# One mixer stage: the row products move into the convolutions' PSUM buffer

## The chip, the cores and the metric

The kernel runs on one core of a Trainium2 chip. Its time is the device time of one execution in microseconds (us). Before the change it is 8252.89 us, the median of three runs from 8251.84 to 8252.9. The core's engines run side by side, each through its own queue in order: TensorE (PE, with its weight loads PEld), VectorE (DVE), ScalarE (ACT), GpSimd (POOL) and SyncE (SP), which here only issues DMA transfers. They are ordered among one another by semaphores alone.

## The reference

64 images of 128 channels and 32 x 32 pixels go through a binarised convolution block with a residual, and then, as 65536 tokens of 128 channels, through a graph attention that gates four experts, again with a residual. Cut to what matters:

```python
def _ln_c(v, eps=1e-06):   # over the channels of one pixel
def _ln_t(v, eps=1e-05):   # over the channels of one token
...
x = x + _L0_conv_ref(_ln_c(x), ...)     # sign(x+b11) -> 3x3 conv with signs of w1 -> bn -> +x -> prelu
                                        # -> sign -> 1x1 conv with signs of w2 -> bn -> + -> prelu
t = _to_tokens(x)                       # (64, 128, 32, 32) -> tokens of 128 channels
t = t + _L0_ffn_ref(_ln_t(t), ...)      # per token: h = x_flat @ W_gat (16 columns) and, per head,
                                        # a_src, a_dst; softmax over 524288 edges; top 2 of 4 experts
x = _from_tokens(t, x)
```

The change lies in the first half and in the first product of the second: for each image the block's output (xm) is normalised per token (tn), and tn is multiplied with W_gat and eight further columns (ROW = 24 columns in all: the "row products").

## The kernel before

The program is a sequence of stages. The first one, mixer, works through the 64 images, and everything after it (a sort of the edges, the attention, the experts) begins once it has ended. Only the mixer is touched.

An image lies in SBUF as 128 channels (partitions) x 1024 pixels. The mixer is a software pipeline by hand: in round k each engine runs body(k), which does one step for each of several images, k to k - 5 (there(k, lag) says whether image k - lag exists). So the order of the instructions on every engine is fixed by the order of the lines in its body. rounds() unrolls the first 8 rounds and the last 7 or more; in between a loop of the engines runs six rounds at a time. after(engine, S[name], n) makes an engine wait until `name` has been signalled for n images.

Three PSUM buffers carry the work: ln1_ps (two images), conv_ps (one image, 128 x 1024) and ln2_ps (one image). In round k:

- conv_ps: TensorE does the 3x3 convolution of image k - 2 into it (L236, 18 matmuls), VectorE reads it as z1 (L334) and makes neg1 (L338); later TensorE does the 1x1 convolution of image k - 3 into it (L255), which VectorE reads as z2 (L350).
- ln2_ps: TensorE turns xm of image k - 4 into it (L265 calls turned(), L225; signal xT2). VectorE takes its moments (moments(), L312 and L319), ScalarE the deviation sd2 (L380), VectorE 1/sd2 and the shift (L325, L327), ScalarE the normalised xt2 (L385, eight ACTIVATEs). In the next round TensorE turns xt2 back into ln2_ps (L245), VectorE copies it to tn (L343), TensorE multiplies tn with the 24 columns into the front of ln2_ps (L260, signal rows), and ScalarE copies these products out to agg and rw (L407, L408, signal rw). Only then may the next xm be turned into the buffer: before L265 stands a wait for rw.
- ln1_ps does the same for the first normalisation: xT1 (L249), moments, sd1, xt1 (L385), back by L242, sg1 and xn (L397, L401).

ScalarE also makes sg2 (L392) and neg2 (L416, from z2); POOL makes out1 (L198), xs (L203) and xm (L208).

A name in a row may stand for two things, since numbers are left out: m_z is z1 or z2, m_sg is sg1 or sg2, m_xt is xt1 or xt2, m_neg is neg1 or neg2, m_out is out1 or out2.

Of the kernel before, what the change touches and what calls it, by code (L numbers as in the profile page):

```python
# [24 lines left out]
ACT = mybir.ActivationFunctionType  # L25
AX = mybir.AxisListType

P = 128
# [18 lines left out]
ROW = 24  # L47
# [15 lines left out]
def need(eng, sem, count):  # L63

    if isinstance(count, int) and count <= 0:
        return
    eng.wait_ge(sem, count)
# [24 lines left out]
def mixer(nc, io, tables):  # L92
# [6 lines left out]
    BLK = PIX // P  # L99
# [7 lines left out]
    xmid_d, norm_d, rows_d, agg = tables["xmid"], tables["norm"], tables["rows"], tables["agg"]  # L107
    with ExitStack() as ctx:
# [14 lines left out]
        wg = sb("wg", [P, ROW]); att = sb("att", [P, 32]); wtmp = sb("wtmp", [P, 32])  # L123
# [13 lines left out]
        def there(k, lag):  # L137

            return not isinstance(k, int) or 0 <= k - lag < IMAGES
        def after(eng, sem, images):  # L140

            need(eng, sem, min(images, IMAGES) if isinstance(images, int) else images)
        def stored(at, turn, lag):

            return 16 * ((at - lag) // 2) + 16 * (WIDE // 2) * turn
# [65 lines left out]
        @block.tensor  # L211
        def _(pe):
            pe.wait_ge(S["ident"], 1)
            pe.wait_ge(S["wsg"], 2)
            wps = conv_ps[:, :].bitcast(BF16)
            for t in range(TAPS + 1):
                src = w1s[:, t, :] if t < TAPS else w2s[:, :]
                last = pe.transpose(wps[:, t*P:(t+1)*P], src, identb[:, :])
            last.then_inc(S["wT"], 1)
            pe.wait_ge(S["wT"], 3)  # L220
            pe.wait_ge(S["params"], 1)

            def turned(out, src, signal):
                for j in range(BLK):
                    last = pe.transpose(out[:, j*P:(j+1)*P], src[:, j*P:(j+1)*P], ident[:, :])  # L225
                last.then_inc(signal, 1)
            def body(k, at, turn):
                if there(k, 2):
                    after(pe, S["sg1"], k - 1)
                    after(pe, S["z1"], k - 2)  # L230
                    after(pe, S["z2"], k - 3)
                    rows_of = H // HALVES
                    for hf in range(HALVES):
                        for t in range(TAPS):
                            dy, dx = t // 3, t % 3
                            last = pe.matmul(conv_ps[:, hf*512:(hf+1)*512], w1T[:, t, :],  # L236
                                             sg1[:, at % 2, hf*rows_of+dy:hf*rows_of+dy+rows_of, dx:dx+W],
                                             start=(t == 0), stop=(t == TAPS - 1))
                    last.then_inc(S["conv"], 1)
                if there(k, 1):  # L240
                    after(pe, S["xt1"], k)
                    turned(ln1_ps[:, (at - 1) % 2, :], xt1[:, :], S["xnT1"])  # L242
                if there(k, 5):
                    after(pe, S["xt2"], k - 4)
                    turned(ln2_ps[:, :], xt2[:, :], S["xnT2"])  # L245
                if there(k, 0):
                    pe.wait_ge(S["x%d" % (at % WIDE)], 16 * (at // WIDE + 1) + 16 * turn)
                    after(pe, S["xn"], k - 1)
                    turned(ln1_ps[:, at % 2, :], xin[:, at % WIDE, :], S["xT1"])  # L249
                if there(k, 3):  # L250
                    after(pe, S["sg2"], k - 2)
                    after(pe, S["z1"], k - 1)
                    after(pe, S["z2"], k - 3)
                    for hf in range(HALVES):
                        last = pe.matmul(conv_ps[:, hf*512:(hf+1)*512], w2T[:, :], sg2[:, hf*512:(hf+1)*512], start=True, stop=True)  # L255
                    last.then_inc(S["conv2"], 1)
                if there(k, 5):
                    after(pe, S["tn"], k - 4)
                    for j in range(BLK):
                        last = pe.matmul(ln2_ps[:, j*ROW:(j+1)*ROW], tn[:, (at - 5) % 2, j*P:(j+1)*P], wg[:, :], start=True, stop=True)  # L260
                    last.then_inc(S["rows"], 1)
                if there(k, 4):
                    after(pe, S["xm"], k - 3)
                    after(pe, S["rw"], k - 4)
                    turned(ln2_ps[:, :], xm[:, at % 2, :], S["xT2"])  # L265
            rounds(pe, FIRST, LAST, TAIL_ROUNDS, WIDE, body)

        @block.vector
# [97 lines left out]
        @block.scalar  # L366
        def _(act):
            act.wait_ge(S["const"], 1)
            act.wait_ge(S["par"], 16 * len(NAMES))
            act.wait_ge(S["w"], 80)  # L370
            act.activation(deviation_v[:, 0:1], col["v1m"], ACT.Sqrt, bias=eps[:, 1:2]).then_inc(S["sdv"], 1)
            act.activation(deviation_v[:, 1:2], col["v2m"], ACT.Sqrt, bias=eps[:, 1:2]).then_inc(S["sdv"], 1)
            act.activation(w1s[:, :, :], w1f[:, :].rearrange("o (i t) -> o t i", t=TAPS), ACT.Sign).then_inc(S["wsg"], 1)
            act.activation(w2s[:, :], w2f[:, :], ACT.Sign).then_inc(S["wsg"], 1)
            act.wait_ge(S["params"], 1)

            def normal(xt, src, sd, mv, rs, nb, e, s_rc, s_bn, s_sd, s_rs, s_turned, s_xt, j):
                after(act, s_bn, j + 1)
                after(act, s_rc, j)
                act.activation(sd[:, :], mv[:, :, 1], ACT.Sqrt, bias=eps[:, e:e+1]).then_inc(s_sd, 1)  # L380
                yield
                after(act, s_rs, j + 1)
                after(act, s_turned, j)
                for b in range(BLK):
                    last = act.activation(xt[:, b*P:(b+1)*P], src[:, b*P:(b+1)*P], ACT.Identity, bias=nb[:, b:b+1], scale=rs[:, b:b+1])  # L385
                last.then_inc(s_xt, 1)

            def body(k, at, turn):
                if there(k, 3):
                    after(act, S["out1"], k - 2)  # L390
                    after(act, S["conv2"], k - 3)
                    act.activation(sg2[:, :], out1[:, (at - 3) % 2, :], ACT.Sign, bias=sign_shift2).then_inc(S["sg2"], 1)  # L392
                if there(k, 1):
                    p = (at - 1) % 2
                    after(act, S["xnT1"], k)
                    after(act, S["conv"], k - 2)
                    act.activation(sg1[:, p, 1:H+1, 1:W+1], ln1_ps[:, p, :].rearrange("p (h w) -> p h w", w=W),  # L397
                                   ACT.Sign, bias=col["b11"]).then_inc(S["sg1"], 1)
                if there(k, 1):
                    after(act, S["z1"], k - 2)  # L400
                    act.activation(xn[:, p, :], ln1_ps[:, p, :], ACT.Identity, bias=shift[:, 0:1]).then_inc(S["xn"], 1)  # L401
                if there(k, 5):
                    q = (at - 5) % 2
                    after(act, S["rows"], k - 4)
                    need(act, S["str%d" % q], stored(at, turn, 5))

                    act.activation(agg[:, bass.ds((k - 5) * BLK, BLK), :], ln2_ps[:, 0:BLK*ROW].rearrange("p (b r) -> p b r", r=ROW)[:, :, 0:16], ACT.Identity)  # L407
                    act.activation(rw[:, q, :, :], ln2_ps[:, 0:BLK*ROW].rearrange("p (b r) -> p b r", r=ROW), ACT.Identity).then_inc(S["rw"], 1)  # L408
                if there(k, 0):
                    one = normal(xt1, ln1_ps[:, at % 2, :], sd1, mv1, rs1, nb1, 0, S["rc1"], S["bn1"], S["sd1"], S["rs1"], S["xnT1"], S["xt1"], k)  # L410
                    next(one)
                if there(k, 3):
                    after(act, S["z2"], k - 2)
                    after(act, S["out2"], k - 3)

                    act.activation(neg2[:, :], z2[:, :], ACT.Relu, bias=relu_shift2, scale=-1.0).then_inc(S["neg2"], 1)  # L416
                if there(k, 0):
                    next(one, None)
                if there(k, 4):
                    two = normal(xt2, ln2_ps[:, :], sd2, mv2, rs2, nb2, 1, S["rc2"], S["bn2"], S["sd2"], S["rs2"], S["xnT2"], S["xt2"], k - 4)  # L420
                    next(two)
                    next(two, None)
            rounds(act, FIRST, LAST, TAIL_ROUNDS, WIDE, body)

class Weights:
# [1436 lines left out]
```

## Time and profile before

| what | value |
|---|---|
| median of three runs | 8252.89 us |
| the profiled execution's own time | 8252.23 us |
| its span, first to last instruction | 8250.5 us |
| mean granted TensorE clock over the span | 0.691 |
| first and last z1 of the mixer (64 images) | 41.3 and 899.6 us |
| last copy to rw, L408 | 951.8 us |
| first instruction of the next stage | 959.03 us |

The page gives the busy time of each engine over the whole span, but the mixer is only about its first 952 us: shares of the span say little about it. It is read by its timeline, a few rounds long, where a row gives the start, the duration, the engine, the line and what the engine waited for. The granted clock is TensorE's, as a share of full speed: 0.5 is 1.2 GHz and 1.0 is 2.4 GHz.

### The profile page before, as it was taken

To read this page: it belongs to the slowest core of one execution; us is meant where nothing else is said; L and a number is where in the kernel's file an instruction comes from. 1 tells how busy PE (TensorE), PEld (TensorE's weight loads), DVE (VectorE), ACT (ScalarE), POOL (GpSimd) and SP (SyncE) were. 2 spreads that over 40 slices of the span, in tenths; PEclk is the share of its full clock that TensorE was granted. 3 is DMA by queue.
4 is the path that set the end of the run, shared out by engine and by line. 5 is a ranking of instruction groups with operands and counts; after the bars stand their busy time and mean duration, and the time that the engine had idled before them with its cause. 6 is when DMAs were issued, how large, how long until landed. Compare 5 with 4: busy or idle time off the path is not lost. (4 is left out here: it accounts for less than half of the span.)

```text
span 8250.5 us, 54271 instructions
## 1 busy us (share of the span) xinstructions
PE 3305.8 (40%) x14835; PEld 2056.6 (25%) x14835; DVE 3592.6 (44%) x6923; ACT 1952.9 (24%) x3827; POOL 4932.6 (60%) x4845
## 2 busy tenths in 40 slices
PE   7888696999002221212222122221212222112079
PEld 4555474666000010101001010010101001001078
DVE  6888699899642221222212122221222222154265
ACT  6777453454001110111101111110111111001011
POOL 4555200000477777777777777777777777787642
PEclk8888798999555665656666565665656566556589
DMA  3444321222111121112212121221212112111267
GB/s 97 123 123 123 103 92 58 77 77 76 38 30 41 41 48 36 48 36 48 48 36 48 36 48 35 48 48 35 48 36 48 41 43 48 35 33 40 64 220 229
DMA packets 344318, 533.74 MB, mean 65 GB/s; under 512 B 159339, under 2 KB 235930, under 8 KB 319066
## 3 DMA queue, kind: packets, MB, share of 16 engines
q1 hardware_dynamic: 196210, 471.31, 16.6%
q0 software_dynamic: 147824, 59.44, 7.1%
q8 instruction: 81, 1.33, 0.1%
q14 instruction: 203, 1.66, 0.1%
HBM read 299.94 MB, written 230.45 MB: 64 GB/s over the span
## 5 line engine op out<-in xcount | busy, mean ns | idle before, releaser
L1136 POOL DMA_INDIRECT e_got<-rows,e_index x4352 | 4186.6, 962 | 1326.1 <-issue 1326.1
L1584 PE MATMUL ex_y_ps<-ex_hh,w_w 128*128 128x512 f32 x1024 | 635.3, 754 | 3786.0 <-ACT ex_hh L1602 3780.9
L1207 DVE TENSOR_TENSOR e_adv<-e_got,e_near 128x256 f32<-128x256 f32 x68 | 53.6, 789 | 3035.2 <-DMA e_got<-rows,e_index 2960.3
L1584 PEld LDWEIGHTS ex_y_ps<-ex_hh,w_w 128*128 128x128 f32 x1024 | 239.9, 245 | 4142.3 <-ACT ex_hh L1602 3833.9
L1151 ACT ACTIVATE e_index<-p_index 128x64 int32 (+1 forms) x68 | 17.3, 255 | 3891.3 <-DMA e_got<-rows,e_index 3891.3
L1566 PE MATMUL ex_hid_ps<-ex_tn,w_w 128*128 128x512 f32 x1024 | 596.1, 713 | 227.1 <-DMA ex_tn<-norm 227.1
L505 PEld LDWEIGHTS o_y_ps<-w_w,o_hh 128*128 128x128 f32 x4096 | 537.2, 192 | 257.6 <-issue 236.2
L660 POOL DMA_DIRECT2D keys<-s_upper x1 | 0.8, 779 | 994.4 <-DVEq L776 994.4
L505 PE MATMUL o_y_ps<-w_w,o_hh 128*128 128x128 f32 x4096 | 542.2, 276 | 16.8 <-ACT o_hh L525 16.8
L491 PE MATMUL o_hid_ps<-o_tn,w_w 128*128 128x512 f32 x1024 | 526.3, 596 | 4.1 <-DMA o_tn<-norm 4.1
L1619 DVE SCALAR_TENSOR_TENSOR ex_z<-ex_y_ps,w_b,ex_gate 128x512 f32<-128x512 f32 x192 | 144.2, 751 | 723.2 <-PE ex_y_ps L1584 723.2
L525 ACT ACTIVATE o_hh<-o_hid_ps,w_b 128x512 f32<-128x512 f32 x512 | 350.8, 687 | 421.6 <-PE o_hid_ps L491 421.6
L1602 ACT ACTIVATE ex_hh<-ex_hid_ps,w_b 128x512 f32<-128x512 f32 x512 | 316.8, 685 | 459.1 <-PE ex_hid_ps L1566 458.3
L385 ACT ACTIVATE m_xt<-m_ln_ps,m_nb,m_rs 128x128 f32<-128x128 f32 x1024 | 369.7, 465 | 31.6 <-DVE m_nb L327 31.6
L1566 PEld LDWEIGHTS ex_hid_ps<-ex_tn,w_w 128*128 128x128 f32 x1024 | 231.1, 232 | 568.1 <-issue 288.5
L208 POOL TENSOR_TENSOR m_xm<-m_out,m_xin 128x1024 f32<-128x1024 f32 x64 | 151.5, 2367 | 353.1 <-issue 295.1
L1709 POOL DMA_INDIRECT c_trow<-sums,c_tidx x256 | 245.2, 958 | 171.9 <-DVE c_tidx L1768 86.2
L236 PE MATMUL m_conv_ps<-m_sg,m_w1T 128*128 128x512 bf16 x1152 | 331.0, 452 | 5.9 <-DVE m_z L350 5.9
L1232 DVE TENSOR_TENSOR_SCAN e_out<-e_near,e_out,e_wgt 128x64 f32<-128x64 f32 x1088 | 272.2, 353 | 2.4
L312 DVE BATCH_NORM_STATS2 m_stats<-m_ln_ps 128x6 f32<-128x128 f32 x1024 | 214.6, 281 | 72.2 <-PE m_ln_ps L225 72.1
L1736 PE MATMUL c_out_ps<-c_ident,c_kept 128*128 128x128 f32 x2048 | 240.2, 276 | 0.0
L1736 PEld LDWEIGHTS c_out_ps<-c_ident,c_kept 128*128 128x128 f32 x2048 | 235.3, 193 | 0.0
(370 smaller groups left out, 5970.1 us busy)
## 6 DMA issues: line engine op xcount, KB each, us to landing
e_got<-rows,e_index POOLq DMA_INDIRECT x4352, 2.4
kept<-o_kept SPq DMA_DIRECT2D x64, 1024.0 KB, 4.4
ex_gate<-gate SPq DMA_DIRECT2D x64, 1024.0 KB, 6.6
c_kept<-kept SPq DMA_DIRECT2D x64, 1024.0 KB, 5.8
sums<-e_out SPq DMA_DIRECT2D x68, 768.0 KB, 3.5
m_xin<-in_x_dram SPq DMA_DIRECT2D x64, 512.0 KB, 4.8
mid<-m_xm SPq DMA_DIRECT2D x64, 512.0 KB, 2.9
norm<-m_tn SPq DMA_DIRECT2D x64, 512.0 KB, 5.0
```

What stands on the lines that cost most here:

```text
L236: last = pe.matmul(conv_ps[:, hf*512:(hf+1)*512], w1T[:, t, :], sg1[:, at % 2, hf*rows_of+dy:hf*rows_of+dy+rows_of, dx:dx+W], start=(t == ...
L385: last = act.activation(xt[:, b*P:(b+1)*P], src[:, b*P:(b+1)*P], ACT.Identity, bias=nb[:, b:b+1], scale=rs[:, b:b+1])
L491: pe.matmul(self.hid_ps[:, g % 2, :], self.weights.w1[:, e, f*P:(f+1)*P], self.tn[:, r % 4, :], start=True, stop=True).then_inc(self.S["hi ...
L505: last_y = pe.matmul(self.y_ps[:, e % 2, b*P:(b+1)*P], self.hh[:, g % 2, b*P:(b+1)*P], self.weights.w2[:, e, f, :], start=(f == 0 and b == ...
L525: act.activation(self.hh[:, g % 2, :], self.hid_ps[:, g % 2, :], ACT.Gelu, bias=self.weights.b1[:, s // HID, s % HID:s % HID + 1]).then_in ...
L1136: pool.indirect_dma_start(got[:, at % 2, c, :], None, rows_d, bass.IndirectOffsetOnAxis(ap=index[:, at % 2, c:c+1], axis=0)).then_inc(S["g ...
L1232: go(v.tensor_tensor_scan(out[:, q, :, ch], kept[:, h, :], wgt[:, h, w, :], out[:, 1 - q, COLS-1, ch:ch+1], ALU.mult, ALU.add))
L1566: last = pe.matmul(self.hid_ps[:, e % 2 * HID + f, :], self.weights.w1[:, e, f*P:(f+1)*P], self.tn[:, at % 2, :], start=True, stop=True)
L1584: last = pe.matmul(self.y_ps[:, :], self.weights.w2[:, e, f, :], self.hh[:, e % 2 * HID + f, :], start=(f == 0), stop=(f == HID - 1))
L1602: last = act.activation(self.hh[:, n, :], self.hid_ps[:, n, :], ACT.Gelu, bias=self.weights.b1[:, e, f:f+1])
L1709: pool.indirect_dma_start(trow[:, k % 2, c, :], None, res_d, bass.IndirectOffsetOnAxis(ap=tidx[:, k % 2, c:c+1], axis=0)).then_inc(S["tg%d ...
L1736: last = pe.matmul(out_ps[:, j, b*P:(b+1)*P], kept[:, u, e, b, :], ident[:, :], start=False, stop=(b == BLKS - 1 and e == EXPERTS - 1))
```

## The change

The row products are written to the front of conv_ps instead of ln2_ps. TensorE turns xm before it makes them, and its wait for rw becomes one for tn. Since conv_ps is shared now, the row products wait for z2 of their round, and the 3x3 convolution waits for rw of the round before. On ScalarE the two copies of the row products move from behind xn to behind xt1, ahead of sd2.

```diff
--- before.py
+++ after.py
@@ -229,6 +229,7 @@
                     after(pe, S["sg1"], k - 1)
                     after(pe, S["z1"], k - 2)
                     after(pe, S["z2"], k - 3)
+                    after(pe, S["rw"], k - 5)
                     rows_of = H // HALVES
                     for hf in range(HALVES):
                         for t in range(TAPS):
@@ -254,15 +255,17 @@
                     for hf in range(HALVES):
                         last = pe.matmul(conv_ps[:, hf*512:(hf+1)*512], w2T[:, :], sg2[:, hf*512:(hf+1)*512], start=True, stop=True)
                     last.then_inc(S["conv2"], 1)
+                if there(k, 4):
+                    after(pe, S["xm"], k - 3)
+                    after(pe, S["tn"], k - 4)
+                    turned(ln2_ps[:, :], xm[:, at % 2, :], S["xT2"])
                 if there(k, 5):
                     after(pe, S["tn"], k - 4)
+                    after(pe, S["z2"], k - 2)
+                    after(pe, S["rw"], k - 5)
                     for j in range(BLK):
-                        last = pe.matmul(ln2_ps[:, j*ROW:(j+1)*ROW], tn[:, (at - 5) % 2, j*P:(j+1)*P], wg[:, :], start=True, stop=True)
+                        last = pe.matmul(conv_ps[:, j*ROW:(j+1)*ROW], tn[:, (at - 5) % 2, j*P:(j+1)*P], wg[:, :], start=True, stop=True)
                     last.then_inc(S["rows"], 1)
-                if there(k, 4):
-                    after(pe, S["xm"], k - 3)
-                    after(pe, S["rw"], k - 4)
-                    turned(ln2_ps[:, :], xm[:, at % 2, :], S["xT2"])
             rounds(pe, FIRST, LAST, TAIL_ROUNDS, WIDE, body)
 
         @block.vector
@@ -399,13 +402,6 @@
                 if there(k, 1):
                     after(act, S["z1"], k - 2)
                     act.activation(xn[:, p, :], ln1_ps[:, p, :], ACT.Identity, bias=shift[:, 0:1]).then_inc(S["xn"], 1)
-                if there(k, 5):
-                    q = (at - 5) % 2
-                    after(act, S["rows"], k - 4)
-                    need(act, S["str%d" % q], stored(at, turn, 5))
-
-                    act.activation(agg[:, bass.ds((k - 5) * BLK, BLK), :], ln2_ps[:, 0:BLK*ROW].rearrange("p (b r) -> p b r", r=ROW)[:, :, 0:16], ACT.Identity)
-                    act.activation(rw[:, q, :, :], ln2_ps[:, 0:BLK*ROW].rearrange("p (b r) -> p b r", r=ROW), ACT.Identity).then_inc(S["rw"], 1)
                 if there(k, 0):
                     one = normal(xt1, ln1_ps[:, at % 2, :], sd1, mv1, rs1, nb1, 0, S["rc1"], S["bn1"], S["sd1"], S["rs1"], S["xnT1"], S["xt1"], k)
                     next(one)
@@ -416,6 +412,13 @@
                     act.activation(neg2[:, :], z2[:, :], ACT.Relu, bias=relu_shift2, scale=-1.0).then_inc(S["neg2"], 1)
                 if there(k, 0):
                     next(one, None)
+                if there(k, 5):
+                    q = (at - 5) % 2
+                    after(act, S["rows"], k - 4)
+                    need(act, S["str%d" % q], stored(at, turn, 5))
+
+                    act.activation(agg[:, bass.ds((k - 5) * BLK, BLK), :], conv_ps[:, 0:BLK*ROW].rearrange("p (b r) -> p b r", r=ROW)[:, :, 0:16], ACT.Identity)
+                    act.activation(rw[:, q, :, :], conv_ps[:, 0:BLK*ROW].rearrange("p (b r) -> p b r", r=ROW), ACT.Identity).then_inc(S["rw"], 1)
                 if there(k, 4):
                     two = normal(xt2, ln2_ps[:, :], sd2, mv2, rs2, nb2, 1, S["rc2"], S["bn2"], S["sd2"], S["rs2"], S["xnT2"], S["xt2"], k - 4)
                     next(two)
```

TensorE, one round in the unrolled part, from the 1x1 convolution to the next round's 3x3 convolution; x7 are the further matmuls of a group, and m_xm marks the turn of xm. Before:

```order
L255 MATMUL m_conv_ps<-m_sg,m_w2T 128x512 [waits m_z2,m_z1,m_sg2]
L255 MATMUL m_conv_ps<-m_sg,m_w2T 128x512
L260 MATMUL m_ln_ps<-m_wg,m_tn 128x24 [waits m_tn]
L260 MATMUL m_ln_ps<-m_wg,m_tn 128x24 x7
L225 MATMUL m_ln_ps<-m_ident,m_xm 128x128 [waits m_rw,m_xm]
L225 MATMUL m_ln_ps<-m_ident,m_xm 128x128 x7
L236 MATMUL m_conv_ps<-m_sg,m_w1T 128x512 [waits m_z2,m_z1,m_sg1]
```

The same place now:

```order
L256 MATMUL m_conv_ps<-m_sg,m_w2T 128x512 [waits m_z2,m_z1,m_sg2]
L256 MATMUL m_conv_ps<-m_sg,m_w2T 128x512
L225 MATMUL m_ln_ps<-m_ident,m_xm 128x128 [waits m_tn,m_xm]
L225 MATMUL m_ln_ps<-m_ident,m_xm 128x128 x7
L267 MATMUL m_conv_ps<-m_wg,m_tn 128x24 [waits m_rw,m_z2,m_tn]
L267 MATMUL m_conv_ps<-m_wg,m_tn 128x24 x7
L237 MATMUL m_conv_ps<-m_sg,m_w1T 128x512 [waits m_z2,m_rw,m_z1,m_sg1]
```

The row products and the turn of xm have changed places, and the wait for rw has moved from the turn to the convolution behind both (the row products' own wait for rw is for the round before).

ScalarE, one round from xn (L401) to the deviation sd2; ISA and REGISTER_ALU rows set up addresses. Before:

```order
L401 ACTIVATE m_xn<-m_ln_ps,m_der 128x1024 [waits m_z1]
L407 ISA [waits m_str1,m_rows]
L407 ACTIVATE agg<-m_ln_ps 128x128
L408 ACTIVATE m_rw<-m_ln_ps 128x192
L67 REGISTER_ALU
L380 ACTIVATE m_sd<-m_mv,m_eps 128x8 [waits m_rc1,m_bn1]
L416 ACTIVATE m_neg<-m_z,m_der 128x1024 [waits m_out2,m_z2]
L385 ACTIVATE m_xt<-m_ln_ps,m_nb,m_rs 128x128 [waits m_xnT1,m_rs1]
L385 ACTIVATE m_xt<-m_ln_ps,m_nb,m_rs 128x128 x7
L380 ACTIVATE m_sd<-m_mv,m_eps 128x8 [waits m_rc2,m_bn2]
```

The same place now:

```order
L404 ACTIVATE m_xn<-m_ln_ps,m_der 128x1024 [waits m_z1]
L67 REGISTER_ALU
L383 ACTIVATE m_sd<-m_mv,m_eps 128x8 [waits m_rc1,m_bn1]
L412 ACTIVATE m_neg<-m_z,m_der 128x1024 [waits m_out2,m_z2]
L388 ACTIVATE m_xt<-m_ln_ps,m_nb,m_rs 128x128 [waits m_xnT1,m_rs1]
L388 ACTIVATE m_xt<-m_ln_ps,m_nb,m_rs 128x128 x7
L420 ISA [waits m_str1,m_rows]
L420 ACTIVATE agg<-m_conv_ps 128x128
L421 ACTIVATE m_rw<-m_conv_ps 128x192
L383 ACTIVATE m_sd<-m_mv,m_eps 128x8 [waits m_rc2,m_bn2]
```

The copies to agg and rw stand behind sd1, neg2 and the eight ACTIVATEs of xt1 now. VectorE, POOL and SP keep their order.

## Rows read from the trace of the kernel before

**Rows 1.** The page's head: the span, and the busy time of each engine.
```profile
span 8250.5 us, 54271 instructions
...
PE 3305.8 (40%) x14835; PEld 2056.6 (25%) x14835; DVE 3592.6 (44%) x6923; ACT 1952.9 (24%) x3827; POOL 4932.6 (60%) x4845
```
**Rows 2.** One line's instructions: `z1` on VectorE, durations in ns, first and last start.
```profile
L334 DVE SCALAR_TENSOR_TENSOR m_z<-m_conv_ps,m_der,m_xn x64: 1277/1284/1286, 41.3 to 899.6; 128x1024 f32<-128x1024 f32 x64
```
**Rows 3.** Timeline of one round: start us, duration us, engine, line, operation, idle before.
```profile
708.91 1.28 DVE L334 SCALAR_TENSOR_TENSOR m_z<-m_conv_ps,m_der,m_xn 128x1024 f32<-128x1024 f32 x1 [0.34 <-PE m_conv_ps L236]
...
710.23 1.58 DVE L338 TENSOR_SCALAR m_neg<-m_z,m_der 128x1024 f32<-128x1024 f32 x1
...
711.73 1.21 DVE L343 COPY m_tn<-m_ln_ps 128x1024 f32<-128x1024 f32 x1
...
712.86 1.67 DVE L312 BATCH_NORM_STATS2 m_stats<-m_ln_ps 128x6 f32<-128x128 f32 x8
...
712.99 1.97 PE L260 MATMUL m_ln_ps<-m_wg,m_tn 128*128 128x24 f32 x16 [0.24 <-DVE m_tn L343]
...
714.72 0.64 DVE L319 BATCH_NORM_AGGREGATE m_mv<-m_stats 128x2 f32<-128x6 f32 x8 [0.19 <-DVE m_stats L312]
715.17 0.28 ACT L407 ACTIVATE agg<-m_ln_ps 128x128 f32 x1 [1.83 <-PE m_ln_ps L260]
715.28 1.25 DVE L350 SCALAR_TENSOR_TENSOR m_z<-m_conv_ps,m_der,m_out 128x1024 f32<-128x1024 f32 x1
...
715.81 1.74 PE L225 MATMUL m_ln_ps<-m_ident,m_xm 128*128 128x128 f32 x8 [0.85 <-ACT m_rw L408]
...
716.56 1.15 ACT L416 ACTIVATE m_neg<-m_z,m_der 128x1024 f32<-128x1024 f32 x1 [0.71 <-DVE m_z L350]
...
717.35 5.15 PE L236 MATMUL m_conv_ps<-m_sg,m_w1T 128*128 128x512 bf16 x18
717.59 1.69 DVE L312 BATCH_NORM_STATS2 m_stats<-m_ln_ps 128x6 f32<-128x128 f32 x8 [0.75 <-PE m_ln_ps L225]
717.62 2.88 ACT L385 ACTIVATE m_xt<-m_ln_ps,m_nb,m_rs 128x128 f32<-128x128 f32 x8
...
720.35 0.33 ACT L380 ACTIVATE m_sd<-m_mv,m_eps 128x8 f32<-128x8 f32 x1
...
722.54 1.28 DVE L334 SCALAR_TENSOR_TENSOR m_z<-m_conv_ps,m_der,m_xn 128x1024 f32<-128x1024 f32 x1 [0.21 <-PE m_conv_ps L236]
722.54 2.37 POOL L208 TENSOR_TENSOR m_xm<-m_out,m_xin 128x1024 f32<-128x1024 f32 x1 [5.48 <-issue]
```
**Rows 4.** Waits from 100 to 850 us: waiter, awaited, us in total, times, longest.
```profile
PE m_ln_ps L225 <- ACT m_rw L408: 45.9, 54, 1.2
```
**Rows 5.** Timeline of the first rounds (0 to 70 us).
```profile
37.12 4.14 PE L236 MATMUL m_conv_ps<-m_sg,m_w1T 128*128 128x512 bf16 x18
...
60.73 5.74 PE L236 MATMUL m_conv_ps<-m_sg,m_w1T 128*128 128x512 bf16 x18 [3.16 <-DVE m_z L350]
61.11 0.15 PEld L236 LDWEIGHTS m_conv_ps<-m_sg,m_w1T 128*128 128x128 bf16 x1 [0.28 <-issue]
...
66.51 1.28 DVE L334 SCALAR_TENSOR_TENSOR m_z<-m_conv_ps,m_der,m_xn 128x1024 f32<-128x1024 f32 x1 [3.42 <-PE m_conv_ps L236]
...
67.83 0.75 DVE L338 TENSOR_SCALAR m_neg<-m_z,m_der 128x1024 f32<-128x1024 f32 x1
```
**Rows 6.** Stretches inside one round: length, busy time by engine, granted clock, DMA.
```profile
717.00:719.40 2.40, 2.40 (x8) 1.02 (x7) 1.69 (x8) 2.40 (x7) 0.06 (x1) 0.50 0.39 72
719.40:722.40 3.00, 3.00 (x15) 1.36 (x14) 2.22 (x11) 2.53 (x9) 0.00 (x0) 0.99 0.00 0
```
**Rows 7.** Timeline of the drain, after the last convolution.
```profile
922.60 1.68 DVE L312 BATCH_NORM_STATS2 m_stats<-m_ln_ps 128x6 f32<-128x128 f32 x8 [5.13 <-PE m_ln_ps L225]
...
932.15 3.61 PE L260 MATMUL m_ln_ps<-m_wg,m_tn 128*128 128x24 f32 x16 [1.32 <-DVE m_tn L343]
...
938.42 1.68 DVE L312 BATCH_NORM_STATS2 m_stats<-m_ln_ps 128x6 f32<-128x128 f32 x8 [6.32 <-PE m_ln_ps L225]
```

## The prediction

> **What bounds the kernel now.** I read the page's head first. No engine is busy for more than 60% of the span [rows 1], and these shares mix stages, so they don't say what a mixer round costs. The mixer's own pace stands in one line: 64 instances of z1, the first at 41.3 and the last at 899.6 us [rows 2], so 858.3 / 63 = 13.62 us per round. Nothing of the later stages runs beside it (the table on time and profile before has its last copy to rw and the next stage's first instruction), so what a round gains or loses is gained or lost in full.
>
> Next the timeline of one round [rows 3], in which z1 starts at 708.91 and again at 722.54, 13.63 us apart. Two loops of waits close in it, each around a PSUM buffer.
>
> The loop around ln2_ps: xm is turned into it at 715.81; VectorE starts its moments at 717.59, having waited 0.75 for that turn; ScalarE takes sd2 at 720.35 and then xt2, TensorE turns that back, and then come tn, the row products, agg, rw and the next turn of xm. In the part shown these last steps stand one round earlier: tn at 711.73, row products at 712.99, agg at 715.17, xm at 715.81, the last with 0.85 of waiting for rw. That wait recurs 54 times between 100 and 850 us, 45.9 us in all [rows 4]. This is the loop that sets the pace today.
>
> The loop around conv_ps: the convolution starts at 717.35 and z1 follows at 722.54. From z1 VectorE runs, without a pause worth naming, neg1, tn, moments 1 and z2: 708.91 to 715.28 + 1.25 = 716.53 [rows 3]. The next convolution may start when z2 has been read, at 716.53, and does at 717.35. So this loop has a slack of 717.35 - 716.53 = 0.82 us per round, and that small number decides the case.
>
> **The change part by part.** *The wait for rw taken from the turn of xm.* On TensorE the turn can start where the row products did, 712.99 instead of 715.81, 2.82 us earlier. xm itself is there: POOL's operation at 722.54 ends at 724.91, so a round of 13.63 earlier at about 711.3, before 712.99. But its reader is VectorE, whose order is unchanged: moments 2 stand behind z2 and the first normalisation's scale and shift. VectorE waited only 0.75 us there [rows 3]. So the loop that sets the pace today would gain at most 0.75 us per round, not 2.82.
>
> *The row products in conv_ps.* They must not overwrite z2's input, so they start after z2 instead of beside moments 1: at 716.53 plus about 0.1. They take 1.97 us [rows 3], at the lower clock 3.61 [rows 7].
>
> *The copies to agg and rw.* On ScalarE they now stand behind neg2 and xt1. neg2 waits for z2 and starts at 716.56; xt1 follows at 717.62 and gives the engine up at 720.35, where sd2 starts now [rows 3]. So agg starts 3.82 us after the end of z2 (720.35 - 716.53), whether the row products end 2.1 us after it, or at the lower clock 3.7 us after it: both are hidden behind ScalarE's queue, the second only just (if it doesn't hide, some 0.1 us per round).
>
> *The wait for rw added to the convolution.* Queued behind it on TensorE is the whole next round, and z1 on VectorE waits for it. From agg's start to the start of the TensorE work that waits for rw it is 715.81 - 715.17 = 0.64 [rows 3]. So the convolution starts 3.82 + 0.64 = 4.46 us after the end of z2, where it had 0.82. By that alone the round grows by 3.64 us.
>
> *The convolution's own length.* TensorE now idles before the row products (from the end of the turn of xm, about 712.99 + 1.74 = 714.7, to 716.6) and again between them and the convolution, about 720.99 - 718.6 = 2.4 us. Today, after idles of 0.24 and 0.85, its first part already runs at a granted clock of 0.50, which is 1.2 GHz, and the rest at 0.99, which is 2.4 GHz [rows 6]; convolution to z1 is 722.54 - 717.35 = 5.19. The nearest row to the new situation is the convolution at 60.73, after an idle of 3.16: 5.74 long, 66.51 - 60.73 = 5.78 to z1 [rows 5]. The bounds: 4.14 when all of it runs fast (at 37.12), and at the lower clock throughout 18 x 0.43, where 0.43 is a weight load and the gap before it at 61.11 (0.15 + 0.28), = 7.7 [rows 5]. I take 5.78, which adds 0.59.
>
> *neg1 without POOL.* Today neg1 takes 1.58 us, beside POOL's xm, which starts at 722.54, together with z1 [rows 3]. In the first rounds neg1 takes 0.75 (at 67.83 [rows 5]), with no POOL instruction on at that moment. In the changed order sd2, and with it out2 and xm, come right behind rw, so at about the convolution's start: POOL's 2.37 us are over before the convolution is. So neg1 should be back at 0.75, a saving of 1.58 - 0.75 = 0.83. The Trainium skill, "SBUF — State Buffer", section on two separate sides, says that VectorE in a mode with two ports and GpSimd lock a shared pair of ports for a whole instruction, the loser blocking; the rows agree with 1.58 against 0.75, and by that rule the saving comes whole, while without it the round would be 17.86 instead of the 17.03 below.
>
> The round, walked from one convolution's start to the next: convolution to z1 5.78 [rows 5]; z1 to neg1 710.23 - 708.91 = 1.32; neg1 to tn 1.50 today, less the 0.83 = 0.67; tn to moments 1 1.13; statistics to their aggregate 1.86; to z2 0.56; z2 to neg2 1.28; neg2 to xt1 1.06; xt1 to the next operation on ScalarE 2.73; agg to the convolution 0.64 [rows 3]. Sum 17.03 us against 13.62: 3.41 longer. (The same from the parts: 3.64 + 0.59 - 0.83 = 3.40.)
>
> How often: the wait for rw first bites in the convolution of image 4 and last in that of image 63, so 60 rounds: 60 x 3.41 = 205 us. In the drain no convolution stands between, and there the change helps: a round of it is 938.42 - 922.60 = 15.82 us with the row products of 3.61 ahead of the turn of xm [rows 7]; now the moments of about 2.5 us (1.68, and 0.19 and 0.64 as in rows 3) run beside them. That is some 2.5 us in each of three rounds, about 8 us. Sum: 205 - 8 = +197 us. The profiled execution took 8252.23 us (its span and 1.7 us around it), 0.66 below the median of the three runs. 8252.2 + 197 = 8449 us.
>
> The rest costs nothing: the DMA of rw to rows goes out up to a round's part later, in front of xm's store in SP's queue, but xm ends after rw in both kernels, so SP waits for xm anyway; input images are loaded two rounds ahead.
>
> **The rivals.** (a) *The clock stays high.* Every turn before the row products runs on as today, and if the convolution came at full clock as at 37.12, the round would be 17.03 - 1.6 = 15.4: 60 x 1.8 - 8 = +99, 8351 us. Against it: today's idles, shorter than the new ones, already bring 0.50 [rows 6].
>
> (b) *The clock stays low through the convolution.* 7.7 instead of 5.74 is 1.96 more per round, 60 x 5.37 - 8 = +314, 8566 us. For it: two idles in a row. Against it: in the rows shown even the convolution after 3.16 us of idling sped up halfway [rows 5].
>
> (c) *neg1 stays at 1.58*, because its length isn't POOL's doing or because xm comes later than I work out: 60 x 4.24 - 8 = +246, 8498 us.
>
> (d) *The loop around ln2_ps still decides, and it shortens.* Then the round gets its 0.75 us of VectorE's waiting back: 60 x 0.75 = 45, 8207 us, faster. It decides if row products and both copies fit into the 0.82 us of slack between the end of z2 and the convolution. The row products alone take 1.97 and ScalarE is in neg2 and xt1 for 3.8, so I see no way to it short of a wait that I have misread.
>
> **How the numbers follow.** Forecast 0.72 (its own range 8410 to 8490, mostly the convolution between 5.1 and 6.4 us); (a) 0.09, (b) 0.09, (c) 0.07, (d) 0.03. The range for 8 in 10 takes in (c) and much of the ground towards (a) and (b): 8375 to 8525. A difference of 0.2%, about 16 us, is what a measurement of this kernel can tell from none; all cases but (d) lie far above it: slower 0.96, within 0.02, faster 0.02.
>
> **What would show it.** In the profile after: z1 every 17.0 us. The wait of TensorE's L225 for rw (45.9 us) gone, in its place L237 waiting for L421's rw, some 2.4 us in each of 60 rounds. The row products waiting for z2, near 1.8 us each. agg starting as xt1 ends, with no wait for the products. neg1 at 0.75. Moments 2 without a wait for the turn. The convolution near 5.7 with a granted clock of 0.5 in its first half. It would be wrong if agg waited for the row products instead of following xt1, if the convolution's wait were hidden by another that ends later, or if rounds stayed near 13.6.

## The result and the profile after

The changed kernel takes 8442.43 us (median of eight runs, 8438.77 to 8444.3) against 8252.27 of the kernel before in the same runs: a ratio of 1.023, 95% interval 1.0219 to 1.0241. It is 190 us slower; 8449 was forecast.

One line of the profile after answers to [rows 2], z1 on VectorE (durations in ns, first and last start in us):

```profile
L337 DVE SCALAR_TENSOR_TENSOR m_z<-m_conv_ps,m_der,m_xn x64: 1283/1284/1285, 42.6 to 1098.9; 128x1024 f32<-128x1024 f32 x64
```

From first to last 1056.3 us instead of 858.3. One round of its timeline, answering to [rows 3] (start us, duration us, engine, line, operation, idle before):

```profile
710.51 1.28 DVE L337 SCALAR_TENSOR_TENSOR m_z<-m_conv_ps,m_der,m_xn 128x1024 f32<-128x1024 f32 x1 [4.08 <-PE m_conv_ps L237]
...
711.83 0.76 DVE L341 TENSOR_SCALAR m_neg<-m_z,m_der 128x1024 f32<-128x1024 f32 x1
...
712.50 1.22 DVE L346 COPY m_tn<-m_ln_ps 128x1024 f32<-128x1024 f32 x1
...
713.86 1.06 PE L225 MATMUL m_ln_ps<-m_ident,m_xm 128*128 128x128 f32 x8 [0.34 <-DVE m_tn L346]
...
716.05 1.25 DVE L353 SCALAR_TENSOR_TENSOR m_z<-m_conv_ps,m_der,m_out 128x1024 f32<-128x1024 f32 x1
...
717.34 1.15 ACT L412 ACTIVATE m_neg<-m_z,m_der 128x1024 f32<-128x1024 f32 x1 [0.87 <-DVE m_z L353]
...
717.41 2.74 PE L267 MATMUL m_conv_ps<-m_wg,m_tn 128*128 128x24 f32 x16 [2.48 <-issue]
...
718.40 2.88 ACT L388 ACTIVATE m_xt<-m_ln_ps,m_nb,m_rs 128x128 f32<-128x128 f32 x8
...
721.13 0.31 ACT L420 ACTIVATE agg<-m_conv_ps 128x128 f32 x1
...
721.80 5.73 PE L237 MATMUL m_conv_ps<-m_sg,m_w1T 128*128 128x512 bf16 x18 [1.66 <-ACT m_rw L421]
...
723.63 2.35 POOL L208 TENSOR_TENSOR m_xm<-m_out,m_xin 128x1024 f32<-128x1024 f32 x1 [5.79 <-issue]
...
727.57 1.28 DVE L337 SCALAR_TENSOR_TENSOR m_z<-m_conv_ps,m_der,m_xn 128x1024 f32<-128x1024 f32 x1 [4.08 <-PE m_conv_ps L237]
```

z1 comes every 17.06 us here; over all 63 intervals the mean is 16.77, since the first rounds and the last are shorter. The turn of xm follows tn (713.86), as the change says. The row products, put down to "issue", start 0.1 us after z2 (716.05 + 1.25 = 717.30). agg has no wait: it starts as xt1 frees ScalarE, 3.83 us after the end of z2, and the convolution 0.67 after that. The waits between 100 and 1000 us (waiter, awaited, us in total, times, longest) show the exchange against [rows 4]:

```profile
DVE m_z L337 <- PE m_conv_ps L237: 213.5, 52, 4.6
...
PE m_conv_ps L267 <- issue: 131.5, 53, 2.6
...
PE m_conv_ps L237 <- ACT m_rw L421: 87.8, 53, 2.5
```

VectorE, which hardly waited for the convolution before, now waits 4.1 us for it per round.

### The profile page after: what moved, and what is told of

It is laid out like the page before. It is cut to its first block and busy times, and to the rows that moved or that the text cites. A ratio compares the mean times of both kernels' runs of the same rounds, so it can differ in the third digit from the quotient of the medians.

```text
span 8440.6 us, 54395 instructions
## 1 busy us (share of the span) xinstructions
PE 3341.2 (40%) x14835; PEld 2070.6 (25%) x14835; DVE 3538.1 (42%) x6923; ACT 1959.2 (23%) x3827; POOL 4931.1 (58%) x4845
## 3 DMA queue, kind: packets, MB, share of 16 engines
q14 instruction: 203, 1.66, 0.1%
## 5 line engine op out<-in xcount | busy, mean ns | idle before, releaser
L237 PE MATMUL m_conv_ps<-m_sg,m_w1T 128*128 128x512 bf16 x1152 | 366.3, 488 | 104.0 <-ACT m_rw L421 97.5
L198 POOL TENSOR_TENSOR m_out<-m_neg,m_z 128x1024 f32<-128x1024 f32 x64 | 150.6, 2353 | 274.9 <-DVE m_neg L341 274.9
```

## The experiments

Eight kernels were run, each timed against the kernel before on the same chip. A round's length here is always (last z1 - first z1) / 63 in the profiled execution: 13.62 us for the kernel before, 16.77 for the changed kernel. A saving against the changed kernel is the difference of the two distances from the kernel before, 190 us for the changed kernel.

**1. The copies ahead of xt1.** In body of ScalarE:

```diff
-                if there(k, 0):
-                    next(one, None)          # xt1
                 if there(k, 5):              # agg, rw
                     ...
+                if there(k, 0):
+                    next(one, None)
```

Expected:

> The changed kernel with one thing moved: on ScalarE the two copies of the row products (agg, rw) stand ahead of xt1 instead of behind it. My theory (the convolution waits for copies that queue behind neg2 and xt1 on ScalarE): the copies follow the row products, which take 2.74 us in the changed kernel and start about 0.1 after z2, so the convolution starts some 3.5 us after the end of z2 instead of 4.5; the round falls from 17.07 by about 1 us to 16.1, 58 x 1 = 58 us less, 8384 us. Rival (the row products on TensorE, late because they wait for z2, decide, and ScalarE's queue hides behind them): no change, 17.07 and 8442 us.

Measured: 8394.08 us, ratio 1.0178 (1.0161 to 1.0195); 16.08 us per round. So ScalarE's queue ahead of the copies was the later of the two, and moving xt1 out of it is worth 0.7 us per round (16.77 to 16.08) and 45 us in all, where 1 us and 58 were expected. The copies came about as soon as reckoned: in the two rounds below the convolution starts 3.77 and 3.31 us after the row products' start, where it was 4.39 in the changed kernel. But the convolution gave part of that back, as TensorE's timeline shows:

```profile
671.92 2.91 PE L267 MATMUL m_conv_ps<-m_wg,m_tn 128*128 128x24 f32 x16 [2.47 <-issue]
675.69 5.95 PE L237 MATMUL m_conv_ps<-m_sg,m_w1T 128*128 128x512 bf16 x18 [0.85 <-ACT m_rw L419]
...
688.57 2.53 PE L267 MATMUL m_conv_ps<-m_wg,m_tn 128*128 128x24 f32 x16 [2.48 <-issue]
691.88 6.37 PE L237 MATMUL m_conv_ps<-m_sg,m_w1T 128*128 128x512 bf16 x18 [0.78 <-ACT m_rw L419]
```

The wait behind the row products is down to 0.8 us, but with the 2.5 us idle ahead of them still there the convolution takes 5.4 to 7.0 us from round to round, where it took 5.73.

**2. The row products in ln1_ps.** The half of ln1_ps that sg1 and xn have read is free until the next input image is turned into it (ScalarE's two copies read from there too):

```diff
-                    after(pe, S["rw"], k - 5)          # ahead of the convolution
...
                     after(pe, S["xn"], k - 1)
+                    after(pe, S["rw"], k - 5)
                     turned(ln1_ps[:, at % 2, :], xin[:, at % WIDE, :], S["xT1"])
...
-                    after(pe, S["z2"], k - 2)
-                    after(pe, S["rw"], k - 5)
+                    after(pe, S["xn"], k)
+                    after(pe, S["rw"], k - 6)
-                        last = pe.matmul(conv_ps[:, j*ROW:(j+1)*ROW], ...)
+                        last = pe.matmul(ln1_ps[:, (at - 1) % 2, j*ROW:(j+1)*ROW], ...)
```

Expected:

> The changed kernel with the row products in the free half of ln1_ps instead of conv_ps (they wait for xn there, and the next turn of an input image into that half waits for rw), copies on ScalarE behind xt1 as in the changed kernel. So only the sharing of conv_ps is undone. My theory (the sharing alone brings the loss): the convolution no longer waits for rw, rounds fall back to the old length plus what the copies add in front of sd2, 0.3 to 0.4 us: about 13.9 to 14.0, so 8252 + 60 x 0.35 = 8273 us. Rival (the new places of the instructions on ScalarE and TensorE cost, whatever buffer they use): near 17 us per round, 8400 us or more.

Measured: 8285.54 us, ratio 1.0042 (1.0025 to 1.0059); 14.34 us per round. With the same order on TensorE and ScalarE, 153 of the 190 us are gone once conv_ps isn't shared: the sharing is the cause. What is left, 0.72 us per round, is more than the 0.35 expected for the copies ahead of sd2, and the trace shows where it comes from. Two of its rounds, 15.10 and 14.03 us long, and the granted clock during the turn of xt2 in each (columns as in [rows 6]):

```profile
684.03 1.28 DVE L337 SCALAR_TENSOR_TENSOR m_z<-m_conv_ps,m_der,m_xn 128x1024 f32<-128x1024 f32 x1
...
685.89 1.97 PE L225 MATMUL m_ln_ps<-m_ident,m_xt 128*128 128x128 f32 x8 [2.83 <-ACT m_xt L388]
...
687.99 1.23 DVE L346 COPY m_tn<-m_ln_ps 128x1024 f32<-128x1024 f32 x1 [0.84 <-PE m_ln_ps L225]
...
699.13 1.28 DVE L337 SCALAR_TENSOR_TENSOR m_z<-m_conv_ps,m_der,m_xn 128x1024 f32<-128x1024 f32 x1
...
701.00 1.09 PE L225 MATMUL m_ln_ps<-m_ident,m_xt 128*128 128x128 f32 x8 [2.83 <-ACT m_xt L388]
...
713.16 1.28 DVE L337 SCALAR_TENSOR_TENSOR m_z<-m_conv_ps,m_der,m_xn 128x1024 f32<-128x1024 f32 x1
```

```profile
685.89:687.86 1.97, 1.97 (x9) 1.97 (x10) 1.26 (x1) 1.97 (x3) 1.34 (x2) 0.50 0.15 60
701.00:702.09 1.09, 1.09 (x10) 1.09 (x11) 1.09 (x1) 1.09 (x2) 0.78 (x1) 1.00 0.00 0
```

The round with the turn at 2.4 GHz is as long as expected. In the other the turn runs at 1.2 GHz, and VectorE waits 0.84 us for it ahead of tn. The idle ahead of the turn is 2.83 us in both.

**3. The copies in the gap of ScalarE.** As 2, and agg and rw between sd2 and xt2:

```diff
                     next(two)                # sd2
+                if there(k, 5):              # agg, rw, from ln1_ps
+                    ...
+                if there(k, 4):
                     next(two, None)          # xt2
```

Expected:

> As the run with the row products in ln1_ps, but the two copies stand between sd2 and xt2, where ScalarE idles 0.47 us for VectorE's shift. Here xm is turned as soon as tn has been copied, at no cost elsewhere. The prediction's view (the loop around ln2_ps sets the pace of the kernel before, and up to 0.75 us per round is to be had): 12.9 us per round, 8252 - 45 = 8207 us. A rival view, which I now hold likelier after a second look at the timeline (the pace was set just as much by a loop without the row products: z2, neg2 1.28, xt1 1.06, sd2 2.73, xt2 0.80, turn of xt2 2.96, tn 1.28, moments 1 1.13, aggregate 1.86, z2 0.56, in all 13.66): no gain, 13.6 us per round, 8245 to 8253 us.

Measured: 8233.65 us, ratio 0.9982 (0.9972 to 0.9991); 13.57 us per round. It is 15 us faster than the kernel before, not 45, and little of that comes from the rounds: they give 3.4 us in all (13.62 to 13.57, 63 times), and the drain, from the last z1 to the last rw, takes 40.8 us instead of 52.2. Its timeline:

```profile
711.08 1.25 DVE L353 SCALAR_TENSOR_TENSOR m_z<-m_conv_ps,m_der,m_out 128x1024 f32<-128x1024 f32 x1
...
712.37 1.15 ACT L412 ACTIVATE m_neg<-m_z,m_der 128x1024 f32<-128x1024 f32 x1 [0.87 <-DVE m_z L353]
...
712.48 4.13 PE L236 MATMUL m_conv_ps<-m_sg,m_w1T 128*128 128x512 bf16 x18 [0.82 <-DVE m_z L353]
...
713.42 2.89 ACT L388 ACTIVATE m_xt<-m_ln_ps,m_nb,m_rs 128x128 f32<-128x128 f32 x8
...
716.17 0.33 ACT L383 ACTIVATE m_sd<-m_mv,m_eps 128x8 f32<-128x8 f32 x1
...
716.97 2.90 ACT L388 ACTIVATE m_xt<-m_ln_ps,m_nb,m_rs 128x128 f32<-128x128 f32 x8
...
718.06 1.28 DVE L337 SCALAR_TENSOR_TENSOR m_z<-m_conv_ps,m_der,m_xn 128x1024 f32<-128x1024 f32 x1
...
718.36 2.36 POOL L208 TENSOR_TENSOR m_xm<-m_out,m_xin 128x1024 f32<-128x1024 f32 x1 [5.48 <-issue]
...
719.37 1.89 DVE L341 TENSOR_SCALAR m_neg<-m_z,m_der 128x1024 f32<-128x1024 f32 x1
...
719.93 1.09 PE L225 MATMUL m_ln_ps<-m_ident,m_xt 128*128 128x128 f32 x8 [2.44 <-ACT m_xt L388]
...
721.19 1.21 DVE L346 COPY m_tn<-m_ln_ps 128x1024 f32<-128x1024 f32 x1
...
722.32 1.67 DVE L315 BATCH_NORM_STATS2 m_stats<-m_ln_ps 128x6 f32<-128x128 f32 x8
...
724.73 1.25 DVE L353 SCALAR_TENSOR_TENSOR m_z<-m_conv_ps,m_der,m_out 128x1024 f32<-128x1024 f32 x1
```

The loop to see here, called A below: z2, neg2, xt1, sd2, xt2, turn of xt2, tn, moments 1, z2 again, 13.65 us (711.08 to 724.73). No row product stands in it. TensorE waits 2.44 us for xt2, and the convolution ends at 716.61, 1.45 us before z1 starts (718.06). At tn a side branch of A closes too: from sd2 also out2, xm on POOL and neg1 follow, and VectorE starts tn as neg1 ends (721.26), 0.17 us after the end of the turn of xt2 (721.02).

**4. The idles filled.** The changed kernel with

```diff
+                    after(pe, S["xn"], k)
+                    for j in range(16):      # ahead of the row products, 14 more behind them
+                        pe.transpose(ln1_ps[:, (at - 1) % 2, (j%8)*P:(j%8+1)*P], ident[:, :], ident[:, :])
```

Expected:

> The changed kernel with 16 more transposes of the identity on TensorE ahead of the row products and 14 behind them, into the free half of ln1_ps (they write nothing that is read), so that TensorE hardly idles before the convolution. My theory on the convolution's length (the new idles bring the clock down, and that is worth 5.73 - 4.14 = 1.6 us per round): if the clock stays at its upper level the convolution takes 4.1 to 4.3 us and the round 15.5, 58 x 1.5 = 87 us less, 8355 us. Rival (the clock falls all the same, as it did before the change with idles under 1 us): the convolution stays at 5.1 to 5.8 us, 8410 to 8450 us.

Measured: 8372.8 us, ratio 1.0151 (1.0134 to 1.0168); 15.70 us per round. Two of its rounds on TensorE:

```profile
644.30 4.13 PE L237 MATMUL m_conv_ps<-m_sg,m_w1T 128*128 128x512 bf16 x18 [0.89 <-ACT m_rw L426]
...
675.81 4.94 PE L237 MATMUL m_conv_ps<-m_sg,m_w1T 128*128 128x512 bf16 x18 [0.23 <-ACT m_rw L426]
```

The granted clock during these two convolutions (columns as in [rows 6]):

```profile
644.30:648.43 4.13, 4.13 (x20) 1.95 (x21) 1.58 (x3) 3.66 (x10) 2.30 (x1) 1.00 0.18 24
675.81:680.75 4.94, 4.94 (x20) 2.15 (x21) 1.57 (x3) 3.98 (x10) 2.35 (x1) 0.83 0.14 20
```

More work on TensorE made the kernel 66 us faster (124 us above the kernel before instead of 190): the idles cost it its clock. The convolution is back at 4.13 in some rounds and at 4.2 to 4.9 in others, so not all of the 87 us came.

**5 and 6. xt1 by one ACTIVATE**, once in the kernel before and once in that of 3:

```diff
-                for b in range(BLK):
-                    last = act.activation(xt[:, b*P:(b+1)*P], ..., bias=nb[:, b:b+1], scale=rs[:, b:b+1])
+                if e == 0:
+                    last = act.activation(xt[:, :], src, ACT.Identity, bias=nb[:, 0:1], scale=rs[:, 0:1])
+                else: ...                    # xt2 as it was
```

Expected:

> The kernel before, with xt1 made by one ACTIVATE of 128x1024 (some 1.15 us) with the first block's scale and shift, instead of eight (2.88 us); it leaves out the other seven blocks' scales. Two loops could set the pace before: A, through z2, neg2, xt1, sd2, xt2, tn, moments 1 (13.66 by the timeline), and B, around ln2_ps with the row products and rw. A gets 1.7 us shorter, B only what sd2 waited for ScalarE behind xt1, at most 0.2. If both were near ties, as I think: the round stays near 13.4, 8240 us. If A alone set the pace and B had room: 12 to 12.9 us per round, 8150 to 8210 us.

> The run with the row products in ln1_ps and the copies between sd2 and xt2, and xt1 again by one ACTIVATE (it leaves out seven blocks' scales). Now both loops are shorter. If A and B were near ties: only here does the round fall, to 12.1 to 12.9 us (the loop around conv_ps, convolution 5.2, z1 to the end of z2 6.8 to 7.6, a start of 0.1), 60 x 0.7 to 1.5 us less than before, 8160 to 8210 us. If B never mattered: the same as the kernel before with the short xt1.

Measured: 5 takes 8214.04 us, ratio 0.9957 (0.9943 to 0.9971), 13.22 us per round; 6 takes 8168.82 us, ratio 0.9903 (0.9887 to 0.992), 12.49 per round. Taking 1.7 us from loop A (xt1 takes 1.19 us instead of 2.88) gives 0.40 per round while the row products are in ln2_ps, and 1.08 where they aren't. The 13.22 is a mean, from the slowest of 5's five executions (8225.85 us): most of its rounds still take 13.5 to 13.7, and six take 11.4 to 11.7. What holds the others shows in the waits between 100 and 850 us (waiter, awaited, us in total, times, longest), in the kernel before and in 5:

```profile
ACT m_sd L380 <- DVE m_mv L319: 1.0, 1, 1.0
```

```profile
ACT m_sd L380 <- DVE m_mv L319: 75.4, 56, 1.7
```

Before, ScalarE waited only once for VectorE's moments ahead of a deviation: sd2 was held by ScalarE's own queue, by xt1, which is loop A. In 5 it waits for moments 2 in every round, which is the loop around ln2_ps (B). So the two loops were nearly tied, with A the later at sd2, and either alone keeps most rounds above 13.5. Nor are the 1.08 all of the 1.7: in 6, z1 waits for a convolution that takes 4.13 us in some rounds and 5.5 to 5.8 in others, so the loop around conv_ps comes next:

```profile
DVE m_z L337 <- PE m_conv_ps L236: 36.6, 31, 1.3
```

**7. neg2 on POOL**, in the kernel of 3, to shorten A with all blocks' scales in place (the shift that neg2 gets here has b23 in it, which belongs to xs alone; the work is the same):

```diff
-                    act.activation(neg2[:, :], z2[:, :], ACT.Relu, bias=relu_shift2, scale=-1.0).then_inc(S["neg2"], 1)
...
+                    pool.tensor_scalar(neg2[:, :], z2[:, :], last_shift, 0.0, ALU.add, ALU.min).then_inc(S["neg2"], 1)
...
-                    v.scalar_tensor_tensor(out=out2[:, :], in0=neg2[:, :], scalar=one_less_slope[:, 1:2], ...)
+                    v.scalar_tensor_tensor(out=out2[:, :], in0=neg2[:, :], scalar=excess_slope2, ...)
```

Expected:

> The run with the row products in ln1_ps and the copies between sd2 and xt2, and neg2 made by POOL (2.85 us, between xs and xm, where POOL idles 5.4 us) instead of ScalarE; out2 takes the opposite sign of its slope. If the loop z2, neg2, xt1, sd2, xt2, tn, moments 1 (loop A, 13.65 us in that run) sets the pace, as I hold now: xt1 starts behind VectorE's 1/sd1 and shift, some 1.65 us after the start of z2 instead of 2.34, so the round is 0.6 to 0.7 us shorter, about 13.0, and the time 8234 - 40 = 8194 us. Rival (another loop closes at the same length, through conv_ps or POOL's longer queue): no change, 8225 to 8240 us, or slower if POOL's neg2 holds out2 up.

Measured: 8236.6 us, ratio 0.9987 (0.9978 to 0.9996); 13.52 per round, no better than 3. POOL's neg2 takes 3.70 us, not 2.85, and in the second half of the rounds the convolution swung between 4.13 and 6.94.

**8. The same with fillers on TensorE** (and the shift of neg2 put right):

```diff
+                    for j in range(8):       # ahead of the turn of xt2; six more behind the row products
+                        pe.transpose(ln1_ps[:, at % 2, (4+j%4)*P:(5+j%4)*P], ident[:, :], ident[:, :])
```

Expected:

> The run with neg2 on POOL, with that product's shift corrected (it had b23 in it, which the kernel leaves out there) and with filler transposes of the identity on TensorE: eight ahead of the turn of xt2 (1.0 us in an idle of 1.7) and six behind the row products (0.8 us in an idle of 0.8). Theory: in the run before, loop A did get shorter, and the convolution ate it, at 4.13 us in one round and 6.94 in the next, because TensorE idled more; with the fillers the clock stays up, the convolution takes 4.13 each time, and a round 12.3 to 12.6 us: 8252 - 60 x 1.15 = 8183 us, 8165 to 8195. Rival (the lower clock was a by-product and another loop, POOL's with neg2 of 3.70 in it, holds the round): 13.4 to 13.6 us, 8225 to 8240 us.

Measured: 8232.72 us, ratio 0.9981 (0.9972 to 0.999); 13.39 per round. The convolution is at 4.13 in all but a few rounds now, and it hardly matters: the rival holds.

```profile
714.43 2.35 POOL L199 TENSOR_TENSOR m_out<-m_neg,m_z 128x1024 f32<-128x1024 f32 x1 [0.63 <-DVE m_neg L355]
...
716.77 2.84 POOL L204 TENSOR_SCALAR m_xin<-m_xin,m_der 128x1024 f32<-128x1024 f32 x1
...
719.59 3.70 POOL L208 TENSOR_SCALAR m_neg<-m_z,m_der 128x1024 f32<-128x1024 f32 x1
...
723.32 1.28 DVE L379 SCALAR_TENSOR_TENSOR m_out<-m_neg,m_der,m_z 128x1024 f32<-128x1024 f32 x1 [0.38 <-POOL m_neg L208]
...
724.52 1.28 DVE L351 SCALAR_TENSOR_TENSOR m_z<-m_conv_ps,m_der,m_xn 128x1024 f32<-128x1024 f32 x1
...
725.84 1.83 DVE L355 TENSOR_SCALAR m_neg<-m_z,m_der 128x1024 f32<-128x1024 f32 x1
...
727.74 2.35 POOL L199 TENSOR_TENSOR m_out<-m_neg,m_z 128x1024 f32<-128x1024 f32 x1 [0.63 <-DVE m_neg L355]
```

out1, xs and neg2 stand back to back on POOL, then out2, z1, neg1 and out1 again: a third loop, 13.31 us in this round.

## Why the prediction was right, and where it was wrong

*The wait added to the convolution* held term by term: agg 3.83 us after z2 (3.82 forecast), the convolution 0.67 after agg (0.64), the row products hidden behind xt1 although they took 2.74 us (1.97 to 3.61 forecast). Two of the signs came out otherwise, without touching the sum: TensorE idled 2.48 us ahead of the row products, not 1.8, since the turn of xm took 1.06 us and not 1.74, and its wait for rw was 1.66, not 2.4, since the row products took longer. Run 2 shows that the shared buffer is the cause, run 1 that ScalarE's queue sets its size.

*The convolution's length*: 5.73 us (5.74). The granted clock in two stretches of the round after (length, busy time of each engine, clock, DMA), against [rows 6]:

```profile
721.80:725.10 3.30, 3.30 (x8) 1.13 (x9) 1.57 (x3) 2.83 (x10) 1.47 (x1) 0.50 0.21 30
725.10:727.50 2.40, 2.40 (x13) 1.14 (x12) 0.00 (x0) 1.15 (x2) 0.88 (x1) 0.99 0.23 94
```

The first 3.3 us run at 1.2 GHz, the rest at 2.4, as in the row I had taken it from. Run 4 shows that the idles ahead of it are the reason. That the length came out to 0.01 us is luck: that row had one idle of 3.16 us ahead of it, this convolution has two, of 2.48 and 1.66, and in run 1, with 2.5 and 0.8, it took anything from 5.4 to 7.0.

*neg1 without POOL*: 0.76 us, as forecast. Run 3 shows the other side: there xm starts 0.3 us behind z1 again (718.36 and 718.06), and neg1 takes 1.89.

*The sum.* 197 us were forecast and 190 came. From image 3 to image 62 the rounds grew by 3.43 us each (z1 at 75.73 and 1085.97, against 77.89 and 886.05 before; 3.41 forecast), which is 202 us over 59 rounds; the first three rounds got 3.5 us shorter, all of it in the first two, where no xm is turned yet and nothing that the change moves is at work: in the first of them the turns of xt1 and of the next image took 1.09 and 1.04 us where before they took 1.96 and 1.88, at a granted clock from 42 to 48 us of 1.00 against 0.72; the last is 0.7 shorter, because no xt1 stands ahead of the copies in the round before it (I had counted 60 rounds); the drain, from the last z1 to the last rw, is 42.4 instead of 52.2 us (9.8, I said 8); the first z1 is 1.3 later. 202 - 3.5 - 0.7 - 9.8 + 1.3 = 189. Of the 8 us between 197 and 189, 2.2 lie in the start, which I had left out, 1.8 in the drain, and the rest in the rounds that I had counted in full.

*What was wrong*: the step "This is the loop that sets the pace today" and the 0.75 us per round that the change could have brought. I had followed the wait for rw and not the loop. By run 3, which has the gain without the cost, there was next to nothing to be had in the rounds, 0.05 us each: loop A, which goes through ScalarE's queue and the wait for xt2 and not through the row products, was as long as the round itself. Its end in the kernel before, behind the round of [rows 3]:

```profile
723.86 1.61 DVE L338 TENSOR_SCALAR m_neg<-m_z,m_der 128x1024 f32<-128x1024 f32 x1
...
724.11 1.09 PE L225 MATMUL m_ln_ps<-m_ident,m_xt 128*128 128x128 f32 x8 [0.73 <-ACT m_xt L385]
...
725.39 1.21 DVE L343 COPY m_tn<-m_ln_ps 128x1024 f32<-128x1024 f32 x1
```

Run 5 shows that the loop I had named, B, was nearly as long. The forecast was none the worse for this step, since only rival (d) rested on it; its gain of 45 us should have been about 15, most of it in the drain.

What stays open: why the clock comes back later in some rounds than in others, to the convolution in runs 1, 4 and 7 and to the turn of xt2 in run 2.

## What to carry to other kernels

Before a buffer is shared to break one loop of waits, add up the loop of the buffer that takes the guest in: here it had 0.82 us of slack, and the guest with its copies needed 4.50. A repeated wait (45.9 us in all) is no measure of the gain (3.4 us in the rounds of run 3); walk every loop of the round, and take the longest that the change doesn't touch as the floor. Where an engine's order is fixed, a copy that moves behind a long step drags its readers with it.

## What was not expected of the hardware

neg1 (VectorE, 128x1024, float32) beside POOL's xm ends about 0.55 us after xm has ended, however much earlier it started: xm ends at 724.91 in the kernel before and neg1, by its row at 723.86 with 1.61 us, at 725.47; in run 3 xm ends at 720.72 (718.36 + 2.36) and neg1 at 721.26. Over all rounds of the kernel before and of runs 2, 3, 5 and 8 in which xm ends 0.3 to 1.5 us after the start of neg1, neg1 ends 0.54 to 0.57 us behind xm. Alone it takes 0.75 or 0.76. So in these rows it gets some 0.2 us of its work done and then stands still until POOL is through, rather than sharing.

POOL's tensor_scalar with two operations (neg2 in runs 7 and 8) took 3.70 us where the one with a single addition (xs) takes 2.84 for the same 128x1024.
